# FM kernel with 512 indirect gathers: the last gather of every fourth block fetched row by row by SyncE

### What is the reference?

```python
# F = 32 fields, V = 1250 rows each, D = 496, H = 1024, batch B = 2048, all float32
gathered = jax.vmap(lambda table, idx: table[idx], in_axes=(0, 1), out_axes=1)(emb, xi)
e = gathered * xv[:, :, None]
s = jnp.sum(e, axis=1)
qi = 0.5 * (s * s - jnp.sum(e * e, axis=1))
h = jax.nn.relu(xv @ W1 + b1)
y = jnp.concatenate([qi, h], axis=1) @ W2 + b2
```

### What was edited?

The last gather of blocks 3, 7, 11 and 15 is no longer issued by POOL. SP fetches its 128 rows one by one: it loads a row's number from `index_rows` into a register and issues one DMA for that row, in two pieces of 248 elements, into `side`, a buffer of two such sets. POOL issues 508 gathers. ScalarE squares the third and the fourth gather of that stage with two instructions in place of one, and TensorE takes the fourth from `side`.

```diff
--- before.py
+++ after.py
@@ -28,6 +28,21 @@
     halves = hidden // 512
     pairs = 2
     pair_arrived = 16 * GROUPS // pairs
+
+    by_sp = 4
+    side_rows = 16 * P
+    def by_side(i, s):
+
+        return s == quads - 1 and i % by_sp == by_sp - 1
+
+    def arrived(i, s, half):
+
+        short = (i + 1) // by_sp if s == quads - 1 and half == pairs - 1 else 0
+        return (i + 1) * pair_arrived - 16 * short
+
+    def side_arrived(i):
+        return side_rows * (i // by_sp // 2 + 1)
+
     assert per * quads == COLS and gathers == blocks * in_block and dim <= 512
 
     with ExitStack() as ctx:
@@ -51,6 +66,8 @@
 
         weights = sb("weights", [P, 2, quads, GROUPS, COLS])
         gathered = sb("gathered", [P, quads, GROUPS, dim])
+
+        side = sb("side", [P, 2, 2, 256])
 
         weighted = sb("weighted", [P, GROUPS + halves + 1, 512])
         w2_all = sb("w2_all", [P, dim + hidden])
@@ -85,6 +102,8 @@
         index_ready = sem("index_ready")
         weights_ready = sem("weights_ready")
         fetched = [[sem(f"fetched{s}_{half}") for half in range(pairs)] for s in range(quads)]
+        side_fetched = [sem(f"side_fetched{k}") for k in range(2)]
+        side_squared = sem("side_squared")
         squared = sem("squared")
         normed = sem("normed")
         summed = sem("summed")
@@ -115,6 +134,24 @@
                          ).then_inc(w2_loaded, 16)
             sp.dma_start(parts[:, 1 + halves:], b2.to_broadcast([P, 1])).then_inc(w2_loaded, 16)
 
+            for n in range(blocks // by_sp):
+                i = n * by_sp + by_sp - 1
+                g = (i + 1) * in_block - 1
+                if n == 0:
+                    sp.wait_ge(index_ready, 2)
+                if n > 1:
+                    sp.wait_ge(side_fetched[n % 2], side_rows * (n // 2))
+
+                    sp.wait_ge(squared, (i - 2 * by_sp + 1) * quads * pairs)
+                    sp.wait_ge(summed, (i - 2 * by_sp + 1) * quads)
+                for p in range(P):
+                    row = nc.values_load(
+                        index_rows[p:p + 1, g:g + 1], engines=[sp.engine], min_val=0,
+                        max_val=rows - 1,
+                        skip_runtime_bounds_check_because="VectorE has clamped every index")
+                    sp.dma_start(side[p:p + 1, n % 2, :, 0:dim // 2],
+                                 emb[bass.ds(row, 1)].rearrange("r (h c) -> r h c", h=2)
+                                 ).then_inc(side_fetched[n % 2], 16)
             sp.wait_ge(y_rows_ready, 1)
             sp.dma_start(out.rearrange("(c p) o -> c (p o)", p=P), y_rows[:]).then_inc(stored, 16)
             sp.wait_ge(stored, 16)
@@ -137,7 +174,7 @@
 
                         pool.wait_ge(squared, ((i - 1) * quads + s + 1) * pairs)
                         pool.wait_ge(summed, (i - 1) * quads + s + 1)
-                    for j in range(GROUPS):
+                    for j in range(GROUPS - by_side(i, s)):
                         g = i * in_block + s * GROUPS + j
                         nc.gpsimd.indirect_dma_start(
                             out=gathered[:, s, j, :], out_offset=None, in_=emb,
@@ -153,12 +190,22 @@
                 for s in range(quads):
                     for half in range(pairs):
                         pair = slice(pairs * half, pairs * half + pairs)
-                        act.wait_ge(fetched[s][half], (i + 1) * pair_arrived)
+                        act.wait_ge(fetched[s][half], arrived(i, s, half))
                         if i + s > 0:
 
                             act.wait_ge(normed, (i * quads + s - 1) * GROUPS + pairs * (half + 1))
-                        nc.scalar.activation(squares[:, pair, 0:dim],
-                                             gathered[:, s, pair], ACT.Square).then_inc(squared, 1)
+                        if half == pairs - 1 and by_side(i, s):
+                            nc.scalar.activation(squares[:, pair.start, 0:dim],
+                                                 gathered[:, s, pair.start], ACT.Square)
+                            act.wait_ge(side_fetched[i // by_sp % 2], side_arrived(i))
+                            nc.scalar.activation(
+                                squares[:, pair.start + 1, 0:dim].rearrange("p (h c) -> p h c", h=2),
+                                side[:, i // by_sp % 2, :, 0:dim // 2], ACT.Square
+                                ).then_inc(squared, 1)
+                        else:
+                            nc.scalar.activation(squares[:, pair, 0:dim],
+                                                 gathered[:, s, pair], ACT.Square
+                                                 ).then_inc(squared, 1)
 
                 act.wait_ge(summed, (i + 1) * quads)
                 if i > 0:
@@ -181,13 +228,17 @@
                 pe.wait_ge(weights_ready, i + 1)
                 for s in range(quads):
                     for half in range(pairs):
-                        pe.wait_ge(fetched[s][half], (i + 1) * pair_arrived)
+                        pe.wait_ge(fetched[s][half], arrived(i, s, half))
                     if s == 0 and i > 0:
 
                         pe.wait_ge(sum_squared_ready, i)
                     for j in range(GROUPS):
+                        fetched_rows = gathered[:, s, j, :]
+                        if j == GROUPS - 1 and by_side(i, s):
+                            pe.wait_ge(side_fetched[i // by_sp % 2], side_arrived(i))
+                            fetched_rows = side[:, i // by_sp % 2, :, 0:dim // 2]
                         last = nc.tensor.matmul(sum_ps[j * COLS:(j + 1) * COLS, 0:dim],
-                                                weights[:, i % 2, s, j, :], gathered[:, s, j, :],
+                                                weights[:, i % 2, s, j, :], fetched_rows,
                                                 start=(s == 0), stop=(s == quads - 1),
                                                 tile_position=(0, j * COLS))
                     last.then_inc(summed, 1)
```

### What did one profiled run look like?

How to read it: one execution, slowest core, us unless ns; L and a number is a source line. 1 busy time by engine, 2 the same in 40 slices (tenths; PEclk the granted TensorE clock), 3 DMA queues, 4 the chain that set the end, 5 groups by cost and what they waited for, 6 DMA issues and landing times.

```text
span 753.2 us, 4973 instructions
## 1 busy us (share of the span) xinstructions
PE 334.0 (44%) x1122; PEld 64.6 (9%) x1122; DVE 387.7 (51%) x1330; ACT 263.5 (35%) x273; POOL 487.6 (65%) x521
## 2 busy tenths in 40 slices
PE   1546303424044653646335252074636446464363
PEld 0001001000010100101001010010101001010011
DVE  6525625537264744629348274283826446283457
ACT  2314314234152523416135161252615234161334
POOL 6774775757757575766757757575775757667570
PEclk9999655757566565656557565575656656595575
DMA  7774774757747575766757757565675757667570
GB/s 217 204 203 125 203 206 132 202 138 199 205 138 203 156 203 145 204 172 168 204 144 199 203 143 204 168 174 157 189 203 144 205 144 202 168 178 204 142 205 13
DMA packets 33647, 132.08 MB, mean 175 GB/s; under 512 B 8577, under 2 KB 8721, under 8 KB 33586
## 3 DMA queue, kind: packets, MB, share of 16 engines
q0 software_dynamic: 32768, 130.06, 63.2%
q1 hardware_dynamic: 752, 1.31, 0.5%
q10 hardware_dynamic: 98, 0.40, 0.2%
HBM read 131.72 MB, written 0.01 MB: 175 GB/s over the span
## 4 chain that ended last, share of the span: by engine, by line
DVE 43%; issue 26%; another core or an unknown queue 22%; ACT 7%; DMA 1%; POOL 1%; ACTq 0%; PE 0%; DVEq 0%
DVE weighted L271 36%; ACT squares L160 7%; DVE weighted L283 2%; DVE weights L233 2%; DVE weighted L300 1%; POOL gathered L142 1%; DMA gathered<-emb,index_rows 0%; DVE norms_scaled L288 0%; DMA index_raw<-index 0%; DVE partial L305 0%; DVE y L241 0%; ACTq L159 0%; PE norm_ps L209 0%; ACT sum_squared L166 0%
## 5 line engine op out<-in xcount | busy, mean ns | idle before, releaser
L142 POOL DMA_INDIRECT gathered<-emb,index_rows x512 | 486.6, 950 | 245.0 <-issue 146.2
L189 PE MATMUL sum_ps<-gathered,weights 128*32 128x496 f32 x1024 | 293.9, 851 | 408.0 <-issue 171.3
L160 ACT ACTIVATE squares<-gathered 128x992 f32<-128x992 f32 x256 | 255.3, 1000 | 474.2 <-remote 235.3
L271 DVE SCALAR_TENSOR_TENSOR weighted<-squares,w_all 128x496 f32<-128x496 f32 x512 | 318.5, 671 | 197.4 <-issue 136.1
L189 PEld LDWEIGHTS sum_ps<-gathered,weights 128*32 128x32 f32 x1024 | 44.6, 131 | 623.9 <-issue 623.6
L271 DVE DVE_READ_ACCUMULATOR weighted<-squares,w_all 128x1 f32 x512 | 42.4, 83 | 36.9 <-issue 35.8
L283 DVE SCALAR_TENSOR_TENSOR weighted<-hidden_ps,w_all 128x512 f32<-128x512 f32 x32 | 21.4, 690 | 76.4 <-remote 43.1
L202 PE MATMUL hidden_ps<-w_b,value_rows 33*128 33x512 f32 x64 | 34.5, 661 | 0.0
L233 DVE TENSOR_TENSOR weights<-values,own_row 128x16 f32<-128x16 f32 x128 | 16.0, 172 | 35.6 <-issue 35.5
L202 PEld LDWEIGHTS hidden_ps<-w_b,value_rows 33*128 33x128 f32 x64 | 11.8, 207 | 28.4 <-issue 28.4
L176 PE MATMUL norm_ps<-ones,norms_spread 128*128 128x1 f32 x32 | 9.4, 363 | 8.6 <-DVE norms_spread L293 8.6
(11 more groups left out here) (19 smaller groups left out, 7.3 us busy)
## 6 DMA issues: line engine op xcount, KB each, us to landing
gathered<-emb,index_rows POOLq DMA_INDIRECT x512
w_all<-w SPq DMA_DIRECT2D x1, 760.0 KB
values<-value SPq DMA_DIRECT2D x1, 256.0 KB, 2.9
value_rows<-value_t ACTq DMA_DIRECT2D x1, 256.0 KB
index_raw<-index SPq DMA_DIRECT2D x1, 240.0 KB
w_b<-w ACTq DMA_DIRECT2D x1, 128.0 KB
index_raw<-index SPq DMA_DIRECT2D x1, 16.0 KB, 2.9
w_b<-b ACTq DMA_DIRECT2D x1, 4.0 KB
```

Source lines behind the costliest of these rows:

```text
L142: nc.gpsimd.indirect_dma_start(out=gathered[:, s, j, :], out_offset=None, in_=emb, in_offset=bass.IndirectOffsetOnAxis(ap=index_rows[:, g: ...
L160: nc.scalar.activation(squares[:, pair, 0:dim], gathered[:, s, pair], ACT.Square).then_inc(squared, 1)
L189: last = nc.tensor.matmul(sum_ps[j * COLS:(j + 1) * COLS, 0:dim], weights[:, i % 2, s, j, :], gathered[:, s, j, :], start=(s == 0), stop=( ...
L271: nc.vector.scalar_tensor_tensor(weighted[:, j, 0:dim], squares[:, j, 0:dim], -0.5, w2_all[:, 0:dim], ALU.mult, ALU.mult, accum_out=norms[ ...
```

### What were the times without the change?

| what | value |
|---|---|
| time, median of 3 runs | 754.29 us (746.65 to 755.02) |
| profiled execution, its own time | 755.04 us |
| profiled execution, span | 753.2 us |
| POOL busy | 487.6 us (65%) |
| VectorE busy | 387.7 us (51%) |
| TensorE busy (matmul) | 334.0 us (44%) |
| ScalarE busy | 263.5 us (35%) |
| DMA queue of POOL | 32,768 packets, 130.06 MB, 63.2% of 16 engines' span |
| HBM rate over the span | 175 GB/s |
| granted TensorE clock, mean | 0.647 |

### What was expected?

The prediction took the arrival of POOL's gathers, 1.42 us apart, to set the end; four fewer save 5.7 us, with SP's work in idle time, so 754.3 - 5.7 = 748.6 us, given as 749 us, range 741 to 775.

### Did it help?

The kernel now needs 62.1% more time.

| | before | after |
|---|---|---|
| time, median of 10 runs | 753.27 us (746.65 to 755.11) | 1219.95 us (1212.6 to 1229.08) |
| ratio after / before | | 1.621 (95% interval 1.6145 to 1.6274) |
| profiled execution, span | 753.2 us | 1222.8 us |

The kernel became 62% slower. From the page of the kernel after: its header, busy tenths of POOL and the HBM rate in 40 slices, and the chain that ended last by engine.

What follows compares the result with a forecast made beforehand.

Steps and rivals of the forecast that it cites:

- What the change saves: At POOL and its queue: four of 512 gathers taken away, 1.42 us of the path each, 5.7 us in all.
- The sign: Whole kernel: slightly faster, from 754.3 to 748.6 us, under one per cent.
- What SP needs for a row: SP's row loop: 1.41 us available; issue 0.47 us, about 0.9 us left for the load, estimated 1.1 us a row.
- The bytes are still moved: SP's side rows: 512 small transfers in two pieces each carry the bytes; no time was added for them.
- What bounds the kernel before: POOL's stalls: two to four of sixteen DMA engines lag, ScalarE, VectorE and POOL wait for rows; a gather costs 1.42 us.
- The way to the other side: SP's row loop: load takes 1.1 us, a row 1.57 us, kernel about 830 us; slower by over 2% had chance 0.24.
- the chances: Whole kernel: faster by over 2% 0.05, within 2% 0.71, slower by over 2% 0.24.

### Why was the prediction wrong?

Why the kernel became slower, first: one gather of POOL was replaced by 128 trips of SP through four instructions (register load, two register operations, DMA issue). SP has about 1.41 us for a row and took 2.36 us on average (first row at 10.7 us, last at 1214.5 us, 512 rows). TensorE and ScalarE waited four times for SP's rows, 466 us and more in all, and the kernel went from 753.3 to 1220.0 us. With the load and the register operations taken out and constant row numbers in their place, SP's pace fell to 1.11 us a row, nobody waited, and the kernel took 816.4 us: some 404 us of the loss hang on those three instructions a row.

- **What the change saves.** The prediction took 1.42 us off the end for each of four gathers, 5.7 us. With the four gathers gone from POOL and only four plain DMAs and satisfied wait instructions of SP in their place the kernel took 751.7 us against 753.8 us in the same comparison: 2.1 us, a ratio of 0.9976 (0.9964 to 0.9989). The sign held, the term was nearly three times too large, and it hardly mattered. (Without the waits one execution took 748.8 us against 754.1 us, which is too few to say that the waits made the difference.)
- **What SP needs for a row: the step that failed.** The prediction gave SP 1.41 us a row, took 0.47 us of it for the issue, as for the large DMAs at the start, and left about 0.9 us for the load. Even undisturbed this was wrong by a little: load 739 ns, two register operations of 37 and 29 ns that had been left out, issue 607 ns, with gaps 1.58 us on average. That pace alone would end the rows at 10.7 + 512 x 1.58 = 820 us and, with the 8 us that follow the last row, the kernel at about 828 us; this is an estimate from those rows, no run had this pace throughout. Beside POOL's gathers, where most of the time had to be met, a row took 4.1 us. The prediction had priced SP's instructions from a moment at the start when no gather was running. The Trainium skill (DMA: Bandwidth & Descriptors, Latency and other measured facts), which it had cited for the load, states a floor of about 600 ns; the undisturbed 731 to 904 ns agree with a floor, but a floor is not the price beside gathers.
- **What slows SP.** Every kind of instruction that SP ran was slowed, even one that touches neither memory nor a DMA. A run in which SP executed nothing but waits already satisfied had them 1.33 us apart while POOL gathered and 0.06 us apart late in a stall of POOL. Halving the bytes of each gather (DMA share 0.34 in place of 0.65, packets down by a quarter) left a row at 3.9 us and the kernel at 1232.7 us (one execution), so the bytes are not the reason. Nor is it simply that a gather is in flight at that moment. In the run with only waits SP was fast at 10.2 to 13.3 us, beside gathers at a DMA share of 0.74, and it was still slow from 62.3 to 66.3 us, when not one packet moved on the core's DMA engines; it became fast 4 us after the last gather's packets. The slowness follows the gathers with a delay, as if something piled up and drained; what that is stays open. One candidate was not tried: the recording itself. Every timed execution here, those of the kernel before too, comes with an instruction span and a granted clock of its own, so it seems that each ran while the profiler recorded it. Loads and DMA issues recorded with 1 to 4 ns in the slow stretches, which take 731 and 607 ns at the least when it is quiet, also suggest that the records are disturbed there. So no run shows how large the loss would be in an unrecorded execution. The Trainium skill (Runtime: NRT & Kernel Launch, Instruction fetch mechanics) says that instruction fetch is hidden because the sequencer issues more slowly than it is filled, at a floor of about 20 cycles an instruction. The trace agrees as far as it goes: between 30 and 58 us of the run with only waits, where they came 1.33 us apart, neither instruction queue moved a packet.
- **"The bytes are still moved", at no cost to the rest.** This was wrong too. With 512 one-row DMAs of SP that nobody had to wait for, the kernel took 816.4 us; with 256 DMAs of two rows, 783.6 us; with none, 751.7 us: 0.125 us for each DMA. How they do it is not shown. With one gather of 128 rows left to SP, loads and all, it took 778.9 us, 25 us over before, though the rows were there 300 us early; 128 times 0.125 us would be 16 us, so the loads and register operations seem to have a share too. POOL's pitch stays 1.25 us, and its stalls grow from 87 to 155 us with 512 DMAs.
- **What bounds the kernel before.** The prediction read POOL's stall and the low DMA share in it as a few DMA engines lagging, with everybody waiting for their rows. The trace of the kernel before speaks against it in the one block that was followed. The share of 0.25 in POOL's stall at 210 to 217 us is the mean of a busy part and an empty one (columns: length, busy of PE, PEld, DVE, ACT, POOL; clock, DMA share, GB/s):

```profile
210.00:212.30 2.30, 0.00 (x0) 0.00 (x0) 1.28 (x4) 0.68 (x1) 0.36 (x1) 0.50 0.74 199
213.00:216.00 3.00, 0.00 (x0) 0.00 (x0) 0.39 (x1) 1.00 (x1) 0.00 (x0) 0.50 0.00 0
```

For the second half of the stall no DMA engine moved anything, so no one was waiting for lagging rows. The timeline about this stall, in which block 3 ends:

```profile
188.28 1.88 PE L189 MATMUL sum_ps<-gathered,weights 128*32 128x496 f32 x8 [3.09 <-DMA gathered<-emb,index_rows]
...
209.68 1.00 ACT L160 ACTIVATE squares<-gathered 128x992 f32<-128x992 f32 x1 [4.60 <-remote]
...
214.58 1.00 ACT L160 ACTIVATE squares<-gathered 128x992 f32<-128x992 f32 x1 [3.90 <-remote]
...
216.92 1.06 PE L189 MATMUL sum_ps<-gathered,weights 128*32 128x496 f32 x4 [26.76 <-ACT sum_squared L166]
```

TensorE had summed the last gathers of block 3 by 190.2 us and waited from then on for ScalarE, so the rows had landed; ScalarE squared the last two pairs of the block only at 209.7 and 214.6 us, 4.9 us apart, with 3.9 us or more of idle time before each, while VectorE was mostly idle as well (2.14 us busy in the ten from 200 to 210 us). A sequencer whose instructions come slowly during and shortly after gathers would explain this, as it was shown for SP; for ScalarE it was read from the trace only and not tried. The sum of 1.42 us for each gather didn't need this reading, but the reading hid a fact that would have priced SP's loop higher: in this kernel engines are slow to go on though their rows have landed.
- **The way to the other side.** The prediction named the right mechanism for the slower side (SP needs longer for a row than it has) at 1.57 us a row, which is nearly what it takes undisturbed (1.58 us), and about 830 us; that the load would take 1.1 us was not so (0.74 us), the issue and the register operations made up the rest. The slowing beside gathers was not in it, and neither the range nor the chances allowed for it.

### What carries over to other kernels?

Before work is given to an idle engine in many small instructions, price the instruction on that engine beside the traffic that will run with it, not at the quiet start; here that was a factor of 2.6 for a row (4.1 against 1.58 us). 128 rows fetched by number through a register cost SP about 200 us even at the quiet pace, where POOL's one indirect gather costs its queue 1.25 us. And DMAs that nobody waits for aren't free: each small one with a constant row number cost this kernel 0.125 us, with their number and not their bytes. Last, a mean DMA share over a stall can hide a full part and an empty one: split the stretch before reading it as lagging engines.

### What did the runs show of the hardware?

- In a long stream of indirect gathers (in executions that the profiler recorded) every kind of instruction of SP is slowed: a row of four from 1.58 to 4.1 us, satisfied waits from 0.06 to 1.33 us apart. Half the bytes and three quarters of the packets in each gather change it little (3.9 us a row).
- The slowness comes and goes with a delay: satisfied waits were still fast at 13.3 us, over 8 us after POOL's first gather, and slow until 66.3 us, with a DMA share of 0.00 from 62.3 us on.
- A one-row DMA of SP (1,984 bytes in two pieces, address from a register) occupies its sequencer for 607 ns when it is quiet; a register load from SBUF for 739 ns.
- POOL's gathers keep their pitch of 1.25 us whatever SP does; what suffers is the rest of the cycle, and POOL's stalls show it.
